# Values projected in three parts, a shift and two splits moved, counts taken earlier, in a gated cross-attention and expert layer

**Profile.** The page is one execution under the profiler, slowest core; times in us unless marked ns, Lnnn a source line. Parts: engine busy times, 40 slices in busy tenths (PEclk is TensorE's granted clock), DMA queues, the critical chain, the costliest instruction groups (busy, mean ns, idle before and its releaser), DMA issues.

```text
span 1096.0 us, 30597 instructions
## 1 busy us (share of the span) xinstructions
PE 1016.0 (93%) x10160; PEld 774.3 (71%) x10161; DVE 770.4 (70%) x2796; ACT 501.7 (46%) x1011; POOL 421.1 (38%) x604
## 2 busy tenths in 40 slices
PE   5899999999999999999997999999999999798984
PEld 4688999999998888888884455555555555576762
DVE  5567889989967888887767766666666665245553
ACT  2356565656555666765542444444444443011110
POOL 4333565556545455465433122222222210442452
PEclk9788999999999999999999999999999999898996
DMA  9532356232333222332253333333333341575775
GB/s 369 209 107 90 101 187 236 75 100 86 104 111 108 73 74 78 108 109 98 71 195 98 97 116 115 115 115 115 115 115 115 115 144 59 179 259 207 258 249 193
DMA packets 78507, 149.81 MB, mean 137 GB/s; under 512 B 19856, under 2 KB 25104, under 8 KB 75600
## 3 DMA queue, kind: packets, MB, share of 16 engines
q1 hardware_dynamic: 46512, 67.58, 18.7%
q0 software_dynamic: 12848, 35.93, 11.2%
q10 hardware_dynamic: 19056, 45.10, 10.7%
HBM read 93.51 MB, written 55.05 MB: 136 GB/s over the span
## 4 chain that ended last, share of the span: by engine, by line
PE 80%; DVE 8%; issue 8%; ACT 2%; POOL 1%; DMA 1%; SPq 0%; DVEq 0%; another core or an unknown queue 0%; ACTq 0%; POOLq 0%
PE bank L1450 11%; PE bank L1458 8%; PE bank L1558 8%; PE bank L1460 8%; PE bank L1459 8%; PE bank L1534 6%; PE bank L1508 5%; PE bank L1509 5%; PE bank L1510 5%; PE bank L1518 2%; PE bank L1519 2%; PE bank L1520 2%; PE bank L1575 2%; PE bank L1573 2%; PE bank L1574 2%
## 5 line engine op out<-in xcount | busy, mean ns | idle before, releaser
L1508 PE MATMUL bank<-arena,weights 128*128 128x128 f16 x1024 | 185.0, 224 | 10.6 <-issue 10.0
L1509 PE MATMUL bank<-arena,weights 128*128 128x128 f16 x1024 | 184.8, 224 | 8.3 <-issue 8.2
L1510 PE MATMUL bank<-arena,weights 128*128 128x128 f16 x1024 | 184.6, 224 | 8.3 <-issue 8.0
L1450 PE MATMUL bank<-ident,arena 128*128 128x128 f32 (+1 forms) x1336 | 178.4, 269 | 2.5 <-DVE arena L1359 1.7
L629 POOL DMA_INDIRECT arena<-normed_rows,arena x71 | 68.7, 967 | 249.2 <-PE bank L1450 235.7
L1450 PEld LDWEIGHTS bank<-ident,arena 128*128 128x128 f32 (+1 forms) x1336 | 143.1, 141 | 23.4 <-issue 3.5
L586 POOL TENSOR_TENSOR arena<-arena 128x512 f32<-128x512 f32 x96 | 101.1, 1053 | 123.9 <-DVE arena L982 123.1
L1558 PE MATMUL bank<-arena 128*128 128x33 f32 x1024 | 137.2, 280 | 10.3 <-ACT arena L678 10.1
L1558 PEld LDWEIGHTS bank<-arena 128*128 128x128 f32 x1024 | 131.3, 199 | 17.4 <-ACT arena L678 14.9
L982 DVE CUSTOM_DVE_ANT_0 arena<-bank,arena 128x128 f32<-128x128 f32 x512 | 116.9, 284 | 28.2 <-PE bank L1534 27.1
L678 ACT ACTIVATE arena<-bank 128x512 f32<-128x512 f32 x128 | 75.9, 593 | 109.3 <-PE bank L1450 109.0
(11 more groups left out here) (239 smaller groups left out, 2278.2 us busy)
## 6 DMA issues: line engine op xcount, KB each, us to landing
expert_rows<-arena ACTq DMA_DIRECT2D x71, 256.0 KB
arena<-in_x SPq DMA_DIRECT2D x64, 256.0 KB, 3.0
x_rows<-arena SPq DMA_DIRECT2D x49, 256.0 KB, 2.1
arena<-x_rows SPq DMA_DIRECT2D x45, 256.0 KB
weights<-in_w_gu ACTq DMA_DIRECT2D x8, 1024.0 KB, 7.5
normed_rows<-arena SPq DMA_DIRECT2D x32, 256.0 KB
out<-weights ACTq DMA_DIRECT2D x32, 256.0 KB, 2.2
weights<-in_w_down ACTq DMA_DIRECT2D x4, 1024.0 KB, 14.2
```

The costliest lines, as they stand in the source:

```text
L1450: last = t.transpose(dst[:, c * P:(c + 1) * P], src[:, c * P:(c + 1) * P], (ident16 if src.dtype == F16 else ident)[:, :])
L1508: t.matmul(at, shared(c, part, 0, dc), x_hi_c, start=(c == 0), stop=False)
L1509: t.matmul(at, shared(c, part, 0, dc), x_lo_c, start=False, stop=False)
L1510: last = t.matmul(at, shared(c, part, 1, dc), x_hi_c, start=False, stop=(c == EC - 1))
```

**Old kernel.**

| | before |
|---|---|
| median of 3 runs | 1086.62 us (1080.38 to 1094.32) |
| the profiled execution's own time | 1097.76 us |
| span of the profiled execution | 1096.0 us |
| TensorE matmul busy | 1016.0 us (93%) |
| VectorE busy | 770.4 us (70%) |
| ScalarE busy | 501.7 us (46%) |
| GpSimd busy | 421.1 us (38%) |
| TensorE in the chain that ended last | 80% |

**Computes.**

```python
x = x + tanh(g_xattn) * attention(layernorm(x), ctx, ctx, pad_mask, subsq_mask, Wq, bq, Wk, bk, Wv, bv)
h = layernorm(x)
shared = (silu(h @ shared_gate) * (h @ shared_up)) @ shared_down
probs, idx = top_k(softmax(h @ router), 2)
routed = sum over the 2 chosen of 8 experts of prob * ((silu(h @ gate_e) * (h @ up_e)) @ down_e)
x = x + tanh(g_ffn) * (routed + shared)
```

**Change tried.**

- The values of the first half of the batch stay in iteration 2; those of the second are made in iterations 3 and 4, in two parts of two chunks, and each half has an addition of its own on VectorE. The bias of the values lies in another buffer.
- The third exchange of peaks (largest weight sizes) uses an empty part of another bank, and its steps stand one iteration earlier.
- On GpSimd the second shift stands ahead of the mask's multiplication.
- The splits of the expert weights stand ahead of the second copy of turned probabilities (ScalarE) and ahead of the third group of maxima (VectorE); the splits of the shared weights are moved by half an iteration.
- The counts of all tiles are made from the ranks seen so far and the last tile's choice, ahead of the last rank. The plan is cut in two, with other work before and between. One low half of the down weights stands behind the last shared ones.

```diff
-        bv_s = attn
+        bv_s = s_base
-        SPREAD_AT = 256
-        PEAK_BANK = {1: G_BANK, 2: U_BANK, 3: P_BANK}
+        SPREAD_AT = P
+        PEAK_BANK, PEAK_AT = {1: G_BANK, 2: U_BANK, 3: U_BANK}, {1: 0, 2: 0, 3: 2 * P}
...
# GpSimd, body
                 shift(0)
+                shift(1)
                 n, j, u = tile(J, v, LS - 1)
...
                     g.tensor_tensor(mask_bias[u], sub_bias, pad_keep[:, u, :], ALU.mult).then_inc(mask_half, 1)
-                shift(1)
-                if live(n, NT):
                     pool.wait_ge(mask_half, n + 1)
...
# ScalarE, body
+                if isinstance(J, int):
+                    midway(SPAN1 * J + v)
+                else:
+                    split_high(SPAN1 * J + v - HEAD1)
                 take_probs(1)
...
                 if isinstance(J, int):
-                    midway(SPAN1 * J + v)
-                else:
-                    split_high(SPAN1 * J + v - HEAD1)
+                    later_on(SPAN1 * J + v)
                 exponent(1)
                 take_probs(2)
...
-                if it == SHARED_IT + 2:
-                    act.wait_ge(scale_set, 3)
-                    a.activation(shared_halves(0)[0], slot(0), ACT.Copy, scale=w_scale[:, 5:6]).then_inc(prep_hi, 1)
...
             def midway(it):
                 if it == SHARED_IT + 3:
+                    act.wait_ge(scale_set, 3)
+                    a.activation(shared_halves(0)[0], slot(0), ACT.Copy, scale=w_scale[:, 5:6]).then_inc(prep_hi, 1)
+
+            def later_on(it):
+                if it == SHARED_IT + 3:
                     a.activation(shared_halves(1)[0], slot(1), ACT.Copy, scale=w_scale[:, 5:6]).then_inc(prep_hi, 1)
...
# VectorE
-                dve.wait_ge(kv_mm, 2)
-                for b in range(B):
-                    last = d.tensor_tensor(vaug[:, b, :, 0:D], bank[6 + b][:, :].rearrange("p (h d) -> p h d", h=H),
-                                           bv_s.rearrange("p (h d) -> p h d", h=H), ALU.add)
-                last.then_inc(kv_set, 1)
+            def value_rows(b):
+                dve.wait_ge(kv_mm, 2 + b)
+                d.tensor_tensor(vaug[:, b, :, 0:D], bank[6 + b][:, :].rearrange("p (h d) -> p h d", h=H),
+                                bv_s.rearrange("p (h d) -> p h d", h=H), ALU.add).then_inc(kv_set, 1)
...
                     midway(SPAN1 * J + v)
+                else:
+                    split_low(SPAN1 * J + v - HEAD1)
                 maxima(2)
...
-                if not isinstance(J, int):
-                    split_low(SPAN1 * J + v - HEAD1)
                 maxima(EC - 1)
...
                 if it == 2:
-                    keys_and_values()
+                    key_rows()
+                if it == 3:
+                    value_rows(0)
...
                 if it == SHARED_IT + 2:
                     all_peaks(2)
                     scale_of(5, 21, SMALL)
+                if it == SHARED_IT + 3:
                     scale_of(3, 3, SMALL)
...
                 if it == SHARED_IT + 1:
+                    value_rows(1)
                     dve.wait_ge(sdown_in, 16)
...
             rows_listed(N30)
+            shared_base(J27)
             ranked(N31)
             rows_listed(N31)
             d.drain().then_inc(pass1_over, 1)
-            plan()
-            shared_base(J27)
             shared_act(J29)
+            plan_rows()
+            shared_low_half(J29)
             shared_act(J31)
-            shared_low_half(J29)
+            plan_experts()
             shared_low_half(J31)
-            down_low(2)
             shared_act(J30)
...
             shared_low_half(J30)
+            down_low(2)
...
# TensorE
-            def values():
+            def values(b, chunks):
                 pe.wait_ge(v_in, 16)
-                for b in range(B):
-                    for ci in range(EC):
...
+                for ci in chunks:
...
                         if it_is_first(n, k):
                             pe.wait_ge(kv_set, 2)
+                        if isinstance(n, int) and n == 1 and k == 0:
+                            pe.wait_ge(kv_set, 3)
...
                 turn_probs(0)
+                if isinstance(J, int) and SPAN1 * J + v == 4:
+                    values(1, range(2, EC))
                 scores(0)
...
+                if isinstance(J, int) and SPAN1 * J + v == 3:
+                    values(1, range(0, 2))
                 shared_rest(0)
...
                 if it == 2:
-                    values()
+                    values(0, range(EC))
...
+            def count_all():
+                pe.wait_ge(chosen_done, NT)
+                pe.wait_ge(seen_done, N31)
+                t.matmul(bank[P_BANK][:, 0:NX], ones[:, :], seen[:, :], start=True, stop=False)
+                t.matmul(bank[P_BANK][:, 0:NX], ones[:, :], chosen[N31 % 2], start=False, stop=True).then_inc(counts_done, 1)
...
             shared_product(bank[UP_BANK[J31]], x_halves, 1, range(DS // P))
+            count_all()
             rank(N31)
-            shared_product(bank[GATE_BANK[J31]], x_halves, 0, (0, 1))
-            pe.wait_ge(seen_done, NT)
-            t.matmul(bank[P_BANK][:, 0:NX], ones[:, :], seen[:, :], start=True, stop=True).then_inc(counts_done, 1)
             pe.sem_inc(pass1_over, 1)
-            shared_product(bank[GATE_BANK[J31]], x_halves, 0, (2, 3)).then_inc(fu_done, 1)
+            shared_product(bank[GATE_BANK[J31]], x_halves, 0, range(DS // P)).then_inc(fu_done, 1)
```

More of the change, by code:

```diff
@@ L374, in build @@
         EXPERT_IT = 19
+        assert (EXPERT_IT + 1) % 2 == 0
         SHARED_HI, SDOWN_HI, SMALL_HI, EXPERT_HI, DOWN_HI = 1, 3, 4, 5, 5 + EXPERT_CHUNKS
@@ L782, in beside, with at_end @@
                     act.wait_ge(scale_set, 6)
+                at_end(it)
             def midway(it):
                 if it == SHARED_IT + 3:
+                    act.wait_ge(scale_set, 3)
+                    a.activation(shared_halves(0)[0], slot(0), ACT.Copy, scale=w_scale[:, 5:6]).then_inc(prep_hi, 1)
+            def later_on(it):
+                if it == SHARED_IT + 3:
                     a.activation(shared_halves(1)[0], slot(1), ACT.Copy, scale=w_scale[:, 5:6]).then_inc(prep_hi, 1)
+            def at_end(it):
                 if it == SHARED_IT + 4:
@@ L917, in top_peaks @@
                 dve.wait_ge(peak_moved, 2 * k - 1)
-                d.tensor_reduce(peak_top[:, :], bank[PEAK_BANK[k]][:, 0:P], AX.X, ALU.max).then_inc(scale_step, 1)
+                d.tensor_reduce(peak_top[:, :], bank[PEAK_BANK[k]][:, PEAK_AT[k]:PEAK_AT[k] + P], AX.X, ALU.max).then_inc(scale_step, 1)
                 scales[0] += 1
@@ L925, in all_peaks @@
                 dve.wait_ge(peak_moved, 2 * k)
-                d.tensor_copy(peak_all[:, :], bank[PEAK_BANK[k]][:, SPREAD_AT:SPREAD_AT + SPREAD_COLS]).then_inc(peak_read, 1)
+                at = PEAK_AT[k] + SPREAD_AT
+                d.tensor_copy(peak_all[:, :], bank[PEAK_BANK[k]][:, at:at + SPREAD_COLS]).then_inc(peak_read, 1)
                 dve.wait_ge(peak_read, k)
@@ L956, in query_weights, with key_rows @@
                 d.scalar_tensor_tensor(wq[:, 1, :], wq_raw, w_scale[:, 0:1], wq[:, 0, :], ALU.mult, ALU.subtract).then_inc(prep_lo, 1)
-            def keys_and_values():
+            def key_rows():
                 dve.wait_ge(small_in, 96)
@@ L1088, in body @@
                 if isinstance(J, int) and SPAN1 * J + v == EXPERT_IT + 1:
-                    top_peaks(3)
-                if isinstance(J, int) and SPAN1 * J + v == EXPERT_IT + 2:
                     all_peaks(3)
+                    scale_of(1, 16, SMALL)
                 if live(n0, NT):
@@ L1153, in beside @@
                     link(d.tensor_scalar(f_back[:, :], f_back[:, :], gate[:, 1:2], None, ALU.mult))
-                if it == EXPERT_IT + 2:
-                    scale_of(1, 16, SMALL)
+                if it == EXPERT_IT + 1:
                     scale_of(2, 17)
@@ L1178, in midway @@
                     largest(8 + i, raw(i))
+                if it == EXPERT_IT:
+                    whole_peaks((16, 8, 8 + EXPERT_CHUNKS), (17, 4, 4 + DOWN_CHUNKS))
                 if it == EXPERT_IT + 1:
-                    whole_peaks((16, 8, 8 + EXPERT_CHUNKS), (17, 4, 4 + DOWN_CHUNKS))
+                    top_peaks(3)
             def split_low(i):
@@ L1192, in link, with plan_rows @@
                 dve.wait_ge(plan_step, steps[0])
-            def plan():
+            def plan_rows():
                 dve.wait_ge(counts_done, 1)
@@ L1215, in plan, with plan_experts @@
                 d.tensor_copy(slot_row[:, :], row_sf).then_inc(plan_ready, 1)
+            def plan_experts():
+                p3 = passed.rearrange("p (s e) -> p s e", s=SLOTS)
                 link(d.tensor_reduce(expert_f, p3, AX.X, ALU.add))
@@ L1465, in turn_peaks @@
                 pe.wait_ge(peak_set, k)
-                t.transpose(bank[PEAK_BANK[k]][:, 0:P], peak[:, :], ident[:, :]).then_inc(peak_moved, 1)
```

(24 more changed lines are left out.)

**Predicted.** TensorE was taken to bound the first pass, except in its first iterations. Terms of 2.5, 2, 1, zero and 2.5 us summed to 8 us off 1086.6 us: 1079 us, range 1067 to 1091 us.

**After the run.** The kernel now needs 2.9% less time.

The change took the kernel from 1090.47 us to 1057.78 us (medians of 4 runs each; after 1055.75 to 1058.76), a ratio of 0.971 with a 95% interval of 0.9632 to 0.9788. The same kernel, timed again beside later runs, took 1065.28 us (1060.07 to 1066.94) against 1085.34 us, a ratio of 0.9805 (0.9755 to 0.9856). So it is faster by 20 to 33 us; whether by more than 2% the second set leaves open, as its interval holds 0.98. 1079 us had been forecast.

What follows compares the result with a forecast made beforehand.

Steps and rivals of the forecast that it cites:

- the expert weights' splits at their new places: Last eight iterations of the first pass: splits ahead of transposed-weight copy and maxima; counted zero, either sign possible.
- TensorE's clock: Whole kernel: the granted clock can change by more than each single term; no size of its own in the sum.
- 2.5 us for the value matmuls: Early first pass: eight of sixteen value matmuls (about 3.5 us) move into the next two iterations' gaps; 2.5 us saved.
- 1 us for the shared split: First pass: the shared split and the peaks' work of one iteration are spread over two; 1 us saved.
- The strongest rival: Moved splits hold up TensorE by 1.5 us in each of eight iterations and undo the rest: 1091 us; no separate chance.
- The second shift: On GpSimd, ahead of the mask work: about 1 us off the way to an exponential, 2 us over the first pass.
- The end of the pass: Counts no longer wait for the last rank, other work fills the 2.67 us gap; 2.5 us of the second pass's start.
- The second and third pass are untouched: Later passes: claimed untouched by the change, with no term in the sum.

**Why the prediction was wrong.**

The prediction had 1079 us, in a range from 1067 us to 1091 us, with 0.93 for a change within 2% and 0.05 for more. The kernel took 1057.78 us, and 1065.28 us when it was timed again. The direction was right; the size was not. Two steps failed: the expert weights' splits at their new places were put at zero, where the loop gained 9.4 us, and TensorE's clock, which the prediction said could change by more than each of its terms, was left out of the sum, where it makes most of the gain of the start.

**The main cause** is that TensorE waits less in two stretches of the first pass, and that in the first of them its clock falls for a shorter time. The first is the start, tiles 0 to 7: 108.6 us became 95.6 us. TensorE's idle time went from 9.3 us to 5.8 us, and its time at half clock from 37.6 us to 17.1 us, which is 10.2 us of full-speed time; so about 10 us of the 13 us are clock. The second is the loop that also splits the expert weights: tiles 22 to 30 took 135.6 us and then 126.2 us, at full clock in both, and idle TensorE time went from 7.3 us to 0.7 us. With the values whole and the shared weights' halves at their old places, both together, the kernel took 1075.33 us, against 1065.28 us for the changed kernel in the same rounds, and the clock fell again at the places of before. With the expert splits alone at their old places it took 1088.2 us, against 1092.95 us for the kernel before. Over all runs the mean clock was 0.965 before and 0.977 after (medians); what is missing to 1.00, times the length of each kernel, is 38 us and 24 us of full-speed time, so by this estimate 14 us of a gain of 20 us to 33 us are clock.

**The start: 2.5 us for the value matmuls and 1 us for the shared split were forecast; together they are worth 11.7 us.** The prediction took out of the path what was moved and no more. It named the two long stretches of half clock in the profile before (a short one, 3.4 us from 37.7 us on, it did not name) and treated them as given. It read the value matmuls' 5.59 us in the chain as all sixteen; the row has thirteen of them, and all sixteen took 7.08 us. With one part undone at a time the eighth tile (by the start of its low half of x on VectorE) came 3.8 us late (values whole; the matmuls' own time is 3.5 us) and 3.0 us late (shared weights' halves at their old places); with both undone, 11.7 us late, with the mean clock of that stretch back at 0.84. The difference is the clock: 20.5 us at half with either part undone and 34.1 us with both, against 17.1 us. Those losses are read against one trace of the changed kernel. Three traces with the same code up to that tile have it at 114.84 us to 118.99 us, so the 11.7 us could be 9.9 us to 14.1 us, and that the pair costs more than the sum of its parts holds each time, by 2.6 us to 6.7 us.

That shorter waits keep the clock up is argued from the order in the traces. Before, the clock fell at 37.7 us, 44.6 us and 78.7 us, and TensorE's three longest waits in the start ended at 36.4 us, 44.2 us and 78.8 us (1.48 us, 1.86 us and 1.54 us). In the changed kernel one of about this length is left behind the value matmuls, 1.49 us, up to 39.7 us in one trace and 40.1 us in the other. The long fall at 79 us is gone. But behind the wait that is left the clock fell for 10.2 us in one trace and for 3.4 us in the other, and two more falls of 3.4 us have no wait over 0.8 us ahead of them. So the same wait does not bring the same fall each time. The Trainium skill, "TensorE: Matmul & The Clock Gate", section "What's actually happening", says that the throttled state is the default and that activity releases it. The trace agrees in this: before, the stretch from 36 us to 44 us has 6.01 us busy of 8 us, and behind it the clock is 1.2 GHz (0.50) for 17.1 us; TensorE is busy for all 8 us from 52 us to 60 us, and at 61.6 us the clock is back at 2.4 GHz; from 160 us to 300 us TensorE is never idle and the clock stays at 2.4 GHz.

**The loop: zero was forecast, "with either sign possible", and it is 9.4 us.** This is the step that failed outright. The prediction looked at what the splits would now stand ahead of and not at what they had stood ahead of. On ScalarE the split of 1.99 us lay between two exponentials and so ahead of the third copy of turned probabilities, for which TensorE waited 2.4 us, in three iterations. On VectorE the split of 2.7 us stood behind a wait for scores (8.8 us in eight iterations) and ahead of the low half of the second normalisation's result (x2), for which TensorE waited 3.8 us, in the other five. Now it fills VectorE's wait for scores, and both waits of TensorE are gone. The strongest rival, that the moved splits cost 1.5 us in each iteration, was wrong in sign. No run moved one split without the other.

**The second shift: "about 1 us off GpSimd's way to an exponential", 2 us over the first pass, was forecast.** In the steady part, from tile 7 to tile 18, the measured lead over the kernel before doesn't grow at all (14.1 us at tile 7, 14.3 us at tile 18), as the packed TensorE there had suggested. In the loop the shift is needed for the whole gain: with the shift alone back behind the mask the kernel took 1081.95 us, and the loop 134.2 us. Shift and split gate the same copy: the exponential ahead of it waits for the shift, and at its old place the split filled that wait. From the first exponential to that copy ScalarE took 1.4 us to 1.5 us with both moved, 3.28 us with the splits back (as before), and 5.0 us in three iterations with the shift back. With the shift undone 1.4 us of the loop's gain are left, with the splits undone nothing, so two losses of 8.0 us and 18.4 us stand against 9.4 us for both; the 18.4 us hold about 10 us of half clock.

**The end of the pass: 2.5 us forecast, 3.5 us found.** The lead grows from 25.7 us at tile 30 to 29.2 us at the second pass's first slot. The wait of 2.67 us ahead of the plan is gone, and from the plan to that slot it took 22.4 us instead of 24.5 us. But 1.7 us of the 3.5 us are clock (6.8 us at half before, 3.4 us after). No run undid this part, so which of its pieces does what is argued from the two traces.

**"The second and third pass are untouched"** held for the second, whose 71 slots took the same time to within 0.1 us. The third was 12.8 us shorter in the profile shown, with the same code, but 162.3 us long in the second profile of the same kernel. That is spread between executions and is counted neither for nor against the change. What decides the third pass's length was not settled. The gain reads 32.7 us in one set and 20.1 us in the other because both medians differ between the sets: the kernel before had 1090.47 us and 1085.34 us (1080.38 us to 1100.17 us over all its runs), the changed one 1057.78 us and 1065.28 us.

**What to carry to other kernels.**

When TensorE is the bottleneck and its clock falls in a stretch, idle time there can be worth more than its length (here 3.5 us less idle came with 10.2 us of clock); size such a change by the granted clock of that stretch too, and give it a wide range, as the same code had 10.2 us to 17.1 us at half clock there. When side work is moved in an engine's queue, ask what it stood ahead of before as well as after, on each engine, and which wait it could fill. When two pieces of work gate the same instruction, moving one alone may bring nothing. Undoing one part at a time then says which parts are needed but gives no sum: 12.8 us for the shift and 17.4 us for the splits (the differences of their ratios to 0.9805, times 1090 us) can't both be shares of a gain of 20 to 33 us that also holds 10 us at the start. Part of each loss lay behind the part undone, in code that was the same.

**What the runs showed of the hardware that had not been expected.**

The clock fell for 10.2 us in code that is the same in a kernel where it didn't. With the values whole, with the shared weights' halves back, and with both, the kernel came 3.4 us, 3.5 us and 11.9 us later to tile 30 than in the first profile of the changed kernel, and was the same program from there on; all three had a fall of 10.2 us, 11.6 us to 12.1 us behind the start of that tile, and tile 31 came 20.6 us to 20.7 us behind tile 30. The changed kernel had none there in either profile and took 16.9 us. That the moment of arrival decides this is not shown. The Trainium skill, "TensorE: Matmul & The Clock Gate", section "What's actually happening", calls the watch on activity free-running, not tied to the kernel's start; that such a fall comes and goes with a shift of the same work would fit that, but no run here isolates it. The clock also fell without any long pause of TensorE: in the start of the kernel before, 37.6 us were at half clock and no wait was longer than 1.9 us. The same code of the third pass took 151.4, 155.0, 162.3 and 164.2 us in four of the profiles, with a mean clock of 0.92, 0.90, 0.90 and 0.89; over all eight profiles it took 151.4 us to 166.0 us, with 25 us to 40 us at half clock.
